# A wait for one more tile before each fetch of expert result rows

### Which function is being tuned?

```python
B, T, D, E, K, I = 16, 128, 256, 64, 8, 64
x = x + attention(layernorm(x))
x = x + cross_attention(layernorm(x), ctx)
h = layernorm(x)
probs = softmax(h @ gate_w)
topk_w, topk_idx = top_k(probs, K)
topk_w = topk_w / sum(topk_w)
for e in range(E):
    y[e] = (silu(h @ expert_gate_w[e]) * (h @ expert_up_w[e])) @ expert_down_w[e]
x = x + sum_k(topk_w[:, k] * y[topk_idx[:, k]]) + sigmoid(h @ shared_expert_gate_w) * shared_expert(h)
```

### What was edited?

Every fetch but the first of a batch, in batches 0 to 13, gets one more wait: fetch k of batch r waits until 64 + 8r + 16 + k tile results have been written to their buffers by ScalarE. The first fetch of each batch and all of batches 14 and 15 are as before.

```diff
+FETCH_AT = 16
...
                 if g >= GOT_AHEAD:
                     got_until(pool, g - GOT_AHEAD)
+                if k and r < NS - 2:
+                    pool.wait_ge(S("tile_y"), ended("tile_y") + E + 8 * r + FETCH_AT + k)
                 nc.gpsimd.indirect_dma_start(
                     out=got_rows[:, g % GOT_RING, :], out_offset=None, in_=ys[0:T * (E + 8 * r + 8), :],
                     in_offset=bass.IndirectOffsetOnAxis(ap=slot_idx[:, r, k:k + 1], axis=0))\
```

### What did one profiled run look like?

How to read it: one execution, slowest core, us unless ns; L and a number is a source line. 1 busy time by engine, 2 the same in 40 slices (tenths; PEclk the granted TensorE clock), 3 DMA queues, 4 the chain that set the end, 5 groups by cost and what they waited for, 6 DMA issues and landing times.

```text
span 1005.0 us, 20776 instructions
## 1 busy us (share of the span) xinstructions
PE 817.0 (81%) x6280; PEld 637.9 (63%) x6311; DVE 653.9 (65%) x1963; ACT 534.7 (53%) x1373; POOL 583.4 (58%) x768
## 2 busy tenths in 40 slices
PE   5988999999999999877788864316899999999802
PEld 3766777777777776655555532205788888878701
DVE  6757777778787877977677733331465556666635
ACT  1424667677667765755555442203667666666500
POOL 3696667656766851105564445566599255555675
PEclk9987999999999999988888877556999999999955
DMA  5201112222222123635557555425666799989635
GB/s 153 61 21 43 45 51 82 79 56 82 79 68 61 41 43 85 147 101 158 168 163 235 193 168 187 156 87 191 210 206 208 221 263 281 283 266 278 212 98 161
DMA packets 128906, 143.00 MB, mean 142 GB/s; under 512 B 25619, under 2 KB 114262, under 8 KB 128798
## 3 DMA queue, kind: packets, MB, share of 16 engines
q1 hardware_dynamic: 116510, 108.11, 35.8%
q0 software_dynamic: 12288, 33.57, 11.3%
HBM read 78.54 MB, written 62.93 MB: 141 GB/s over the span
## 4 chain that ended last, share of the span: by engine, by line
PE 25%; DMA 20%; POOL 6%; issue 6%; DVE 4%; ACT 1%; SPq 0%; another core or an unknown queue 0%; POOLq 0%; DVEq 0%; ACTq 0%
DMA xs<-xrow,slot_idx 18%; PE bank L2245 8%; PE bank L2260 8%; PE bank L2237 4%; POOL got_rows L2399 3%; POOL xs L1824 2%; PE bank L2252 2%; DVE xmax L1514 2%; PE bank L1504 1%; DMA ctx_in<-xs 1%; DMA got_rows<-ys,slot_idx 1%; DMA ys<-xn 1%; PE bank L1581 1%; PE bank L1606 0%; DVE X L2455 0%
## 5 line engine op out<-in xcount | busy, mean ns | idle before, releaser
L1824 POOL DMA_INDIRECT xs<-xrow,slot_idx x128 | 123.2, 962 | 110.0 <-DMA xs<-xrow,slot_idx 96.5
L2399 POOL DMA_INDIRECT got_rows<-ys,slot_idx x128 | 124.0, 969 | 96.8 <-DMA got_rows<-ys,slot_idx 48.1
L947 ACT ACTIVATE probs<-bank 128x512 f32<-128x512 f32 x192 | 113.9, 604 | 85.6 <-PE bank L759 48.4
L2321 DVE TENSOR_TENSOR hid_s<-gate_s,bank 128x128 f32<-128x128 f32 x192 | 55.1, 287 | 129.6 <-ACT gate_s L2295 128.5
L2245 PE MATMUL bank<-up_res,x_turned 128*128 (+1 forms) x768 | 120.1, 280 | 2.0 <-ACT x_turned L2289 1.9
L2260 PE MATMUL bank<-down_res,hid_t 128*128 (+1 forms) x384 | 117.3, 388 | 0.2
L1681 ACT ACTIVATE probs<-bank 128x512 f32<-128x512 f32 x128 | 75.6, 612 | 70.5 <-PE bank L1581 70.1
L1514 DVE TENSOR_REDUCE xmax<-bank 128x2 f32<-128x512 f32 x128 | 85.2, 687 | 36.9 <-PE bank L1504 36.8
L2245 PEld LDWEIGHTS bank<-up_res,x_turned 128*128 128x128 f32 x768 | 103.2, 195 | 3.0 <-ACT x_turned L2289 2.6
L2289 ACT COPY x_turned<-bank 128x256 f32<-128x256 f32 x192 | 72.5, 378 | 42.9 <-PE bank L2237 41.7
L757 PE MATMUL bank<-query,keys 128*128 128x256 f32 x256 | 82.6, 346 | 0.5 <-ACT probs L947 0.4
(11 more groups left out here) (366 smaller groups left out, 2155.8 us busy)
## 6 DMA issues: line engine op xcount, KB each, us to landing
ys<-y_tile SPq DMA_DIRECT2D x64, 256.0 KB, 3.8
xs<-zero_b SPq DMA_DIRECT2D x16, 512.0 KB, 3.2
ys<-xn SPq DMA_DIRECT2D x32, 256.0 KB
up_res<-in_w_up SPq DMA_DIRECT2D x6, 1280.0 KB, 7.2
keys_x<-key_rows_x SPq DMA_DIRECT2D x32, 192.0 KB, 3.3
ctx_in<-in_ctx SPq DMA_DIRECT2D x32, 128.0 KB, 2.3
key_rows_x<-ctx_hi SPq DMA_DIRECT2D x256, 16.0 KB, 1.5
query_x<-xq_rows_hi SPq DMA_DIRECT2D x64, 64.0 KB, 3.2
```

Source lines behind the costliest of these rows:

```text
L947: nc.scalar.activation(probs[:, u, :], SCORE[u % 2][:], ACT.Exp, scale=SCALE)\
L1824: nc.gpsimd.indirect_dma_start(out=xs, out_offset=bass.IndirectOffsetOnAxis(ap=slot_idx[:, r, k:k + 1], axis=0), in_=xrow[r % XROW_RING][: ...
L2399: nc.gpsimd.indirect_dma_start(out=got_rows[:, g % GOT_RING, :], out_offset=None, in_=ys[0:T * (E + 8 * r + 8), :], in_offset=bass.Indirec ...
```

### How long did it take before?

| | |
|---|---|
| median of three runs | 1005.66 us |
| profiled execution, its own time | 1006.84 us |
| its span in the trace | 1005.0 us |
| TensorE busy | 817.0 us (81%) |
| VectorE busy | 653.9 us (65%) |
| GpSimd busy | 583.4 us (58%) |
| fetches of result rows, L2399 | 128 of 969 ns, 124.0 us; idle before them 96.8 us |
| adding them to X, L2455 | 128 of 481 ns, 61.5 us |

### Faster or slower?

About level: a run takes 0.39% more time than it did.

The kernel after takes 1008.37 us (median of 42 runs, 1002.96 to 1017.62) against 1005.42 us for the kernel before, run beside it (42 runs, 998.99 to 1012.04). The ratio is 1.0039, with a 95% interval of 1.0025 to 1.0054, so the change costs 3.9 us (2.5 to 5.4) in the paired estimate: 0.0039 x 1005.42. The two medians by themselves lie 2.95 us apart.

A forecast was written before the change was run, and what follows sets the result against it. The queue of result-row fetches was taken as the path to the end: 4.1 us more tail, less 0.6 us or so given back and plus a little for added waits, 3.4 us net. Forecast 1009.0 us, 1004.5 to 1011.5 (8 in 10).

The forecast's parts named there:

- The late start: From about 795 us, fetch 1 waits for tile 81, which ends at about 801.3, and moves 5.2 us back.
- The later waits find their tiles done: After fetch 1, tiles run ahead at 1.31 us against 1.72, so the new waits are already satisfied.
- What spaces the fetches: Under the tiles, GpSimd keeps three fetches in flight, each landing in about 5.1 us: 1.72 us per fetch.
- Part comes back: The first fetches after the pause find emptier queues, which gives back 0.6 us or so.
- The exchange into the tail: Behind the tiles, 3.0 more fetches are left for the tail at 1.34 us each, costing 4.1 us.
- The other side: Under the tiles, spaced fetches collide less: pace 1.72 to 1.65 us, kernel about 1003 us; faster by over 0.2%: 0.12.

### Why was the prediction right?

**The cause.** The new waits let the queue of 128 fetches start late, and that queue sets the end. Fetch 1 starts 5.1 us later after tile 72, and the kernel ends 3.9 us later. In all eight traces, with any set of waits, VectorE's last wait for rows ends 2.9 to 3.0 us after fetch 119 starts, 12.3 us of VectorE's work follow without a gap over 0.11 us, and the end comes 7.4 or 7.5 us after the last fetch starts. The last eight fetches are covered by that work. The kernel's other parts up to there only matter through that queue. Here it is cut into its parts, in us, with fetch 1 and the end counted from the start of the copy of tile 72 (the parts are rounded and can miss the end by 0.1):

| kernel | fetch 1 at | 1 to 8 | 8 to 88 | 88 to 127 | 127 to end | end |
|---|---|---|---|---|---|---|
| before | 7.0 | 12.9 | 136.3 | 52.4 | 7.4 | 215.9 |
| the change | 12.1 | 11.5 | 136.7 | 52.1 | 7.5 | 219.8 |
| the change, second trace | 12.0 | 11.3 | 137.2 | 52.0 | 7.5 | 220.0 |
| batch 0's waits alone | 11.9 | 9.8 | 137.1 | 52.3 | 7.4 | 218.5 |
| waits from batch 2 on | 6.4 | 11.7 | 137.9 | 52.2 | 7.5 | 215.7 |
| batch 0's, four tiles later | 17.2 | 11.2 | 134.1 | 52.7 | 7.4 | 222.6 |
| the change, adds six tiles later | 13.1 | 11.2 | 138.2 | 52.3 | 7.4 | 222.3 |
| before, adds six tiles later | 8.0 | 13.3 | 139.0 | 52.8 | 7.5 | 220.5 |

The waits act in the first column. The columns behind it differ too, by up to 5 us, but they do not follow which waits a kernel has: the last row has none and ends at 220.5. Single traces therefore scatter by as much as the change costs, and the timings have to decide. Kernels without batch 0's waits took 1009.86 us beside 1010.22 for the kernel before, and 1012.02 beside 1011.32, ratios 0.9990 and 0.9999; those with them lost, by midpoints of 1.0013 to 1.0053. The change itself took 1008.37 us against 1005.42, ratio 1.0039 (1.0025 to 1.0054), 3.9 us.

**The late start (predicted 5.2 us, measured 5.1).** From the tile pace of 1.31 us the prediction put the end of tile 81, fetch 1's new wait, 5.2 us behind fetch 1's old start. Measured from tile 72 it is 12.1 - 7.0 = 5.1 us. On the absolute clock only 3.5 us show (796.06 to 799.53), because that execution had reached tile 72 already 1.6 us earlier, at 787.5 in place of 789.1.

**The later waits find their tiles done (predicted).** Fetches run at 1.70 us (136.3 / 80), tiles at 1.31. With 84 of the 98 waits in place, those from batch 2 on, the kernel took 1009.86 us against 1010.22, ratio 0.9990 (0.9965 to 1.0014). The bursts of eight, which the change meant to replace, weren't there to be replaced: under the tiles the limit of three in flight spaced the fetches already, and the change took effect on the first few. With batch 0's seven waits alone the ratio was 1.0028 (1.0001 to 1.0054).

**What spaces the fetches (misread).** The prediction had each fetch landing after about 5.1 us, which over three in flight gives 1.7 us. That figure was not the fetches': it belongs to three transfers of 512 KB sent by SyncE's queue some 90 us before the first fetch. In a second trace of the change a fetch landed after 4.7 us in the median under the tiles and after 2.8 us behind them. So the limit of three holds the fetches back under the tiles (4.7 / 3 = 1.6, against 1.7 measured), and behind them it hardly does: there the next fetch mostly starts 1.25 us after the last, the 0.95 us of the instruction and 0.30 of issue. The forecast was not touched by this, since it took both paces, 1.72 and 1.34 us, from the starts of fetches.

**Part comes back (predicted 0.6 us).** Fetches 1 to 8 took 12.9 us before and 11.5 with the change: 1.4 us back. But the kernel with the waits from batch 2 on, equal to the one before up to there, took 11.7, so 1 us or so of this is scatter.

**The exchange into the tail (predicted 3.0 more fetches behind the tiles, at 1.34 us each).** This step was right in its sum and wrong in its parts, and that the sum came out is in part luck. It held the tiles to be untouched. In fact the last tile's copy starts 2.4 us later from tile 72 on (159.4 against 157.0), and only about one more fetch is left behind the tiles: fetch 88 is the first that starts after the start of the last copy in place of fetch 89. Of the 3.9 us, 2.4 are then tiles that the prediction priced at nothing, and 1.5 the longer tail, where it had 4.1. Late rows are one reason for the slower tiles in this trace: VectorE waited 2.0 us for batch 9 between tiles 184 and 188, and there the tiles' lag grew from 0.7 to 2.5 us. But late rows aren't needed for it. In the second trace of the change VectorE waited only once for rows, 1.07 us, and the last tile came 2.3 us late; with batch 0's waits alone it waited for none, and the last tile came 1.2 us late. While the tiles stand, the fetches catch up, so the two losses trade against each other. With VectorE's adds moved six tiles later, no such wait was left; the tiles ended 1.2 us later than before and not 2.4, four more fetches than before were left behind them, and the kernel was no faster for it: 1014.31 us against 1011.32, ratio 1.0041 (1.0015 to 1.0067). Without the waits for tiles and with the same later adds it was 0.9999 (0.9976 to 1.0022). How the change's 3.9 us divide between slower tiles and a later queue is therefore not a fixed figure, and what else slowed the tiles is unexplained.

**Why time lost at the start of such a queue isn't won back.** Between 800 and 945 us the DMA engines are 0.91 busy before and 0.90 after. From 795 to 801 us the share fell from 0.87 to 0.70, as the queue of the fetches had 3.7% in place of 29.3%. The tiles could not use the room, since TensorE was busy 5.98 of these 6 us; from tile 72 to tile 81 they took 11.4 us, against 11.5 before. The Trainium skill, page DMA: Bandwidth & Descriptors, section SWDGE vs HWDGE vs iDMA, says that transfers from GpSimd and from the hardware queues use different queues in a DMA engine, which takes them in turn. The trace shows both at work at once: from 850 to 900 us the hardware queue held 60.9% and the GpSimd queue 30.4%, and a fetch cost 1.70 us under the tiles against 52.4 / 39 = 1.34 us behind them. The same transfer lands after 4.7 us there and after 2.8 us behind the tiles, which is what sharing would give; that taking turns is the reason wasn't isolated.

**The other side (predicted 1003 us if spacing eased the traffic).** It didn't come. The 80 fetches from 8 to 88 took 136.7 and 137.2 us with the change and 136.3 without, so spacing bought nothing, because almost nothing was spaced. A longer pause bought a little: with batch 0's waits four tiles later the 80 took 134.1 us, but the start was 10.2 us late, and the kernel took 1015.49 us, ratio 1.0053 (1.0025 to 1.0081).

**What stays open.** The full change timed again later, where the kernel before took 1010.22 us, gave 1.0013 (0.9995 to 1.0032), less than the first 42 runs; the sign is settled by those alone, the size only to within 2.5 to 5.4 us. Whether the waits of batches 1 to 13 add 1.3 us (219.8 against 218.5 in the traces) or nothing (1011.80 against 1012.17 us in the timings) isn't settled either.

### What carries over to other kernels?

Before a queue of transfers is paced, compare its own pace with that of what it is to follow: where it is the slower one, the pacing acts on the first few transfers alone, and a queue that ends the kernel pays for much of a late start: 3.9 of 5.1 us here, and 5.4 (2.5 to 8.2) of 10.2 with the longer pause. A wait put down to a semaphore is to be tested against the time at which that semaphore was raised: 30 us lay between the two here. And when a tail is late, look also for who waits for the late data earlier on; what is gained back there can be lost in the tail.

### What did the runs show of the hardware that was not expected?

A fetch of 128 rows of 1 KB took 2.8 us in the median from the start of its instruction to landing when no tiles ran beside it (2.7 to 3.5, from 955 us on), and 4.7 us under the tiles (3.6 to 5.9, from 800 to 945 us). These are every fourth fetch of the second trace of the change; the trace with VectorE's adds six tiles later gives 2.9 and 4.6 us. The DMA share was 0.41 from 960 to 995 us in the second trace of the change, and 0.90 under the tiles in the first trace. The Trainium skill, page DMA: Bandwidth & Descriptors, section Anatomy of one DMA, fits a transfer from GpSimd with about 2.0 us plus its bytes over 436 GB/s, an estimate of 2.3 us for 131 KB. The trace behind the tiles comes near it, and its span also holds the 0.95 us of the instruction; under the tiles the measured time is twice the estimate, and it decides.

Most of the scatter between executions arises ahead of this stretch: the eight traces reach tile 72 between 783.6 and 793.8 us. Times measured from there agree within 0.2 us for the two traces of the change (219.8 and 220.0) and for the kernel before and the one with the waits from batch 2 on (215.9 and 215.7), though not in every pair: the two kernels without waits for tiles that differ in when VectorE adds end at 215.9 and 220.5. For comparison, the 12 timed runs of the change on one chip spread from 1009.10 to 1015.61 us.
